# Wide picks of the sort made one step of four columns ahead, in eight buffers

## The chip, the cores and the metric

The kernel runs on one core of one Trainium2 chip. The metric is the device time of one launch in microseconds (us), of which three runs were taken before the change. TensorE is called PE here, VectorE DVE, ScalarE ACT, GpSimd POOL and SyncE SP, as the profile does.

## The reference, cut to what matters

A graph of 3125 nodes (128 features) and 100000 edges (src, dst, 64 attributes, a type out of 8). One plain message layer, then three relational layers over the same edges:

```
aggr = segment_sum((x @ W_lin + b_lin)[dst] + edge_attr @ W_edge + b_edge, src)
x = layernorm(x + relu(aggr))
for l in range(3):                       # relu after the first two
    sums = segment_sum(u[src], dst * 8 + edge_type)
    cnt  = segment_sum(1,      dst * 8 + edge_type)
    u = einsum(sums / max(cnt, 1), W[l]) + u @ root[l] + bias[l]
out = layernorm(x + u)
```

## The kernel before, in words

Before any feature is touched, the kernel ranks and sorts the 100000 edges on the chip. The change lies in the sort that gives every edge its slot for the relational layers. The edges lie in 784 columns of 128; a group is 16 columns, so there are 49 groups, and a group is worked in four steps of four columns.

The sort is one software pipeline over 51 turns of a loop, turn g = 0 to 50, on three engines at once. In turn g, PE (`sort_group`, with the helpers `turn_q`, `pair_keys`, `look_up`, `permute`) and ACT (`rank_group`) rank group g, and PE places group g - 2. One step of PE is, in this order: eight transposes that prepare the next step (`turn_q`, L892 and L894); then four columns, each with a `permute` of group g - 2 (two matmuls of 500 columns into the two banks that collect the sorted list) and a `look_up` of group g (four small matmuls); after the second column `pair_keys` (L901); at the end four matmuls of one column, whose semaphore `looked_up` tells DVE that the step is done. Line 803 is the helper `add` and line 806 the helper `whole`, so most matmuls carry one of these two lines.

A `permute` needs two one-hot operands from DVE: `pick_lo`, made once for a group, and a wide pick of 128 x 1000 bf16 for its column (`pick_hi`, L1419 and called "wide pick" below; there are 784). DVE works in order (`sort_picks`). In step b of turn g it does:

- `take_looked` (L1383): waits for PE's `looked_up` of the step before and multiplies what was looked up;
- in step 0, `place` (L1393 to L1405): from the looked-up values of group g - 1 the positions of its 16 columns, as `hi_f` and `lo_f`;
- four wide picks for this step of group g - 2, each of which waits until PE has used the same column's buffer of the step before (four buffers, semaphore `perm_used`);
- in step 1 `pick_lo` and the one-hots of the next group (`pick_ranked`), in steps 2 and 3 half of `pick_dst` each (all of these are L1229).

Beside this runs another piece of work: the edges' 64 attributes and three words of metadata are scattered to DRAM in rows, 98 chunks of eight indirect DMAs (784, L606), which POOL issues one after the other. ACT builds each chunk in one of four buffers (`build_rows`); chunk i waits until chunk i - 4 has left its buffer:

```
act.wait_ge(ea_in_sem[par], 32 * loaded + 32)
wait_used(act, scattered[b], 16 * CH * n)
```

The first 18 chunks are built before the sort begins. Of the other 80, ACT builds two at the start of each of the turns 0 to 39 (18 + 2g and 19 + 2g), ahead of its copies for that turn (`copy_table` and others), without which PE's `look_up` can't go on. When the 51 turns are over and all rows are scattered, SP begins to load the rows, and the rest of the kernel follows: edge sums, node sums and the three layers.

Of the kernel before, what the change touches and what calls it, by code (L numbers as in the profile page):

```python
# [26 lines left out]
BF16 = mybir.dt.bfloat16  # L27
I32 = mybir.dt.int32
ALU = mybir.AluOpType
# [14 lines left out]
def ds(start, size):  # L44
    return bass.ds(start, size)


def gnn_resnorm(nc, x, src, dst, edge_attr, edge_type, W_lin, b_lin, W_edge, b_edge, W1, root1, b1,
# [5 lines left out]
    COLS = -(-E // (P * CH * 2)) * CH * 2  # L54
# [31 lines left out]
    HI = NS * BLK  # L86
# [10 lines left out]
    GC = 16  # L97
    GROUPS = COLS // GC
    GB = GC // 4
# [11 lines left out]
    with ctx:  # L111
        def sb(name, shape, dt=F32):
            return ctx.enter_context(nc.sbuf_tensor(name, shape, dt))

        def sem(name):
            return ctx.enter_context(nc.semaphore(name))
# [9 lines left out]
        def words(tensor, start, size, dt=F32):  # L126
            return tensor[:, start:start + size] if dt == F32 else tensor[:, start:start + size].bitcast(dt)

        iota_h = sb("iota_h", [P, TA], F16)
# [53 lines left out]
        y_sb = sb("y_sb", [P, NW * R * D])  # L183
# [6 lines left out]
        at = SORT_AT  # L190
# [9 lines left out]
        at += 2 * GC * P  # L200
        bits_st = words(y_sb, at, GC * KEYBITS, F16).rearrange("p (b c k) -> p b c k", b=2, k=KEYBITS)
        at += GC * KEYBITS
        pairs_at = 2 * HALF - 2 * P
        block_j, block_r = words(y_sb, pairs_at - 2 * NS, NS), words(y_sb, pairs_at - NS, NS)
        iota2 = words(y_sb, pairs_at, 2 * P, F16).rearrange("p (d t) -> p d t", t=2)
        assert at <= pairs_at - 2 * NS
        at = 2 * HALF
# [11 lines left out]
        at = NB * CS  # L219
# [37 lines left out]
        at = 0  # L257

        def take(size, dt=F32):
            nonlocal at  # L260
            at += size
            assert at <= MID
            return words(mid, at - size, size, dt)
# [7 lines left out]
        mult = take(COLS)  # L271
# [5 lines left out]
        hi_f = take(2 * GC).rearrange("p (b c) -> p b c", b=2)  # L277
# [5 lines left out]
        later4 = take(2 * P, F16).rearrange("p (i m) -> p i m", i=4)  # L283
        sort_at = at
        pick_lo = take(GC * P, BF16).rearrange("p (b c m t) -> p b c m t", b=2, m=P, t=2)
        pick_hi = take(4 * HI // 2, BF16).rearrange("p (b m) -> p b m", b=4)
        picks_end = at
        at = sort_at
        started = take(TILES)[0:NW, :]
        at = sort_at  # L290
# [15 lines left out]
        prefix = take(NS)  # L306
        block_i, block_a, block_n = take(NS, I32), take(NS, I32), take(NS, I32)
        sort_end = max(at, picks_end)

        at = 0  # L310
        sums = take(NW * SUM)
# [8 lines left out]
        at = late  # L320
        rows = take(RB * BLK * D).rearrange("p (b f) -> p b f", b=RB)
        b_sel = take(2 * BLK * P).rearrange("p (b k m) -> p b k m", b=2, k=BLK)
        at = MID - TILES
# [29 lines left out]
        S = {n: sem(n) for n in names.split()}  # L353
# [29 lines left out]
        def wait_used(eng, semaphore, value):  # L383

            if not (isinstance(value, int) and value <= 0):
                eng.wait_ge(semaphore, value)
# [401 lines left out]
        def _(pe):  # L788
            pe.sem_inc(S["slots_used"], NB)
            pe.sem_inc(S["hist_used"], 2)  # L790
            pe.sem_inc(S["perm_used"], 4)
            pe.sem_inc(S["s_used"], 2)
            for name in ("term_added", "n_made", "n_turned"):
                pe.sem_inc(S[name], 2)
# [7 lines left out]
            def add(o, a, b):  # L802
                return nc.tensor.matmul(o, a, b, start=False, stop=False, skip_group_check=True)  # L803

            def whole(o, a, b):
                return nc.tensor.matmul(o, a, b, start=True, stop=True, skip_group_check=True)  # L806
# [34 lines left out]
            for q in range(2):  # L841
                m = whole(ps[:, 6 + q, 0:HT], ones[0:NW, :], started[:, q * HT:(q + 1) * HT])
# [28 lines left out]
            for rh in range(BLK):  # L871
                pe.wait_ge(S["a_started"], rh + 1)
                for q, bank in enumerate((0, 1, 7)):
                    m = add(ps[:, bank, 0:TA3], ones_h[0:F, :], started_a[:, rh % 2, q * TA3:(q + 1) * TA3])
# [46 lines left out]
            def permute(c, par, ci):  # L921
                pe.wait_ge(S["hi_picked"], c + 1)
                for q in range(2):
                    m = add(ps[:, q, 0:HI // 2], pick_lo[:, par, ci // 2, :, ci % 2],
                            pick_hi[:, ci % 4, q * HI // 2:(q + 1) * HI // 2])
                m.then_inc(S["perm_used"], 1)

            def sort_group(g, par, pair, g0):
# [106 lines left out]
            for l in range(3):  # L1035
                if l:
                    pe.wait_ge(S["h_made_act"], (ACC - DVE_BANKS) * l)
                for w in range(NW + 1):
# [6 lines left out]
                    if w:  # L1045
# [3 lines left out]
                        for q in range(2):  # L1049
                            m = whole(ps[:, 2 + 2 * ((w - 1) % 2) + q, :], kept_hT[:, (w - 1) * P:w * P],  # L1050
                                      w_rel[:, l, 512 * q:512 * (q + 1)])
# [49 lines left out]
        def _(dve):  # L1101
            dve.sem_inc(S["tile_added"], CH)
            dve.sem_inc(S["y_taken_dve"], 2)
            v = nc.vector
# [121 lines left out]
            def pick_of(o, values, n):  # L1226

                pairs = o.shape[1]
                return v.tensor_tensor(o, iota2[:, 0:n, :].unsqueeze(1).to_broadcast([P, pairs, n, 2]),  # L1229
                                       values.unsqueeze(2).to_broadcast([P, pairs, n, 2]), ALU.is_equal)  # L1230

            def in_pairs(values):
                return values.rearrange("p (c t) -> p c t", t=2)
# [136 lines left out]
            def pick_ranked(g, par):  # L1370
                v.tensor_copy(bits_st[:, par, :, :], key_bits[:, ds(g * GC, GC), :])
                pick_qf(g, par, "qf_picked")
# [8 lines left out]
            def take_looked(n, b, par):  # L1381
                dve.wait_ge(S["looked_up"], n + 1)
                v.tensor_tensor(looked[:, par, 4 * b:4 * b + 4, :].rearrange("p (c t) f -> p c t f", t=2),  # L1383
                                LOOKED[b % 2].rearrange("p (c t) f -> p c t f", t=2),
                                pick_f[par][:, 2 * b:2 * b + 2, :, :].rearrange("p c f t -> p c t f"),
                                ALU.mult).then_inc(S["mult_made"], 1)

            def place(g, par):
                def wait_step(k):
                    dve.wait_ge(S["pos_step"], 7 * g + k)  # L1390

                dve.wait_ge(S["mult_made"], GB * g + GB)
                v.tensor_reduce(pos_f[:, :], looked[:, par, :, :], AX.X, ALU.add).then_inc(S["pos_step"], 1)  # L1393
                wait_step(1)
                v.tensor_copy(pos_i[:, :], pos_f[:, :]).then_inc(S["pos_step"], 1)
                wait_step(2)
                v.tensor_scalar(pos_a[:, :], pos_i[:, :], 9, 2, ALU.arith_shift_right, ALU.logical_shift_left
                                ).then_inc(S["pos_step"], 1)
                v.tensor_scalar(pos_b[:, :], pos_i[:, :], BLK - 1, None, ALU.bitwise_and).then_inc(S["pos_step"], 1)
                v.tensor_scalar(pos_c[:, :], pos_i[:, :], 2, P - 1, ALU.arith_shift_right, ALU.bitwise_and  # L1400
                                ).then_inc(S["pos_step"], 1)
                wait_step(5)
                v.scalar_tensor_tensor(hi_f[:, par, :], pos_a[:, :], 1.0, pos_b[:, :], ALU.mult, ALU.add
                                       ).then_inc(S["pos_step"], 1)
                v.tensor_copy(lo_f[:, par, :, :], in_pairs(pos_c[:, :])).then_inc(S["pos_step"], 1)  # L1405

            def sort_picks(g, par, pair, g0):
                for b in range(GB):
                    if g0 >= 1 and (b == 0) and g0 <= GROUPS:
                        take_looked(GB * g - 1, GB - 1, 1 - par)  # L1410
                    if b and g0 < GROUPS:
                        take_looked(GB * g + (b - 1), b - 1, par)
                    if b == 0 and 1 <= g0 <= GROUPS:
                        place(g - 1, 1 - par)
                    if g0 >= 2:
                        for i in range(4):
                            c = GC * g + (4 * b + i - 2 * GC)
                            dve.wait_ge(S["perm_used"], c + 1)
                            v.tensor_scalar(pick_hi[:, i, :], iota_h[:, 0:HI], hi_f[:, par, 4 * b + i:4 * b + i + 1],  # L1419
                                            mult[:, ds(c, 1)], ALU.is_equal, ALU.mult).then_inc(S["hi_picked"], 1)  # L1420
                    if b == 1 and 1 <= g0 <= GROUPS:
                        dve.wait_ge(S["pos_step"], 7 * g)
                        wait_used(dve, S["perm_used"], GC * g + (4 - 2 * GC) if g0 >= 2 else 0)
                        pick_of(pick_lo[:, 1 - par, :, :, :], lo_f[:, 1 - par, :, :], P).then_inc(S["lo_picked"], 1)
                    if b == 1 and g0 < GROUPS - 1:
                        wait_used(dve, S["columns_used"], GB * g if g0 else 0)
                        pick_ranked(g + 1, 1 - par)
                    if b >= 2 and g0 < GROUPS - 1:
                        pick_dst(g + 1, 1 - par, b - 2)
# [5 lines left out]

            dve.wait_ge(S["perm_used"], COLS + 4)
            halves = slot_i[:, :].bitcast(F32).rearrange("p (q t) -> p q t", q=2)
            then(v.tensor_copy(halves, ps[:, 0:2, 0:HI // 2]))  # L1440
            bits(slot_j, slot_i, 16, ALU.logical_shift_right, P - 1, ALU.bitwise_and)
# [94 lines left out]
            for q in range(3):  # L1536
                m = v.tensor_copy(a_code[:, q * TA3:(q + 1) * TA3], ps[:, 5 + q, 0:TA3])
# [68 lines left out]
            for b in range(ACC):  # L1606
                n = min(512, NW * D - 512 * b)
                at = ds(512 * b, n)
# [11 lines left out]
            for w in range(NW):  # L1620
                at = h[:, w * D:(w + 1) * D]
# [27 lines left out]
```

## Time and profile before

| | |
|---|---|
| median of 3 runs | 5022.82 us (5019.01 to 5030.74) |
| the profiled execution's own time | 5020.19 us |
| its span | 5018.4 us |
| mean granted TensorE clock | 0.904 |
| busy: PE, DVE, POOL, ACT | 80%, 67%, 49%, 43% |
| wide picks (L1419) | 784, 384.1 us in all, 551 ns each |
| scatter DMAs (L606) | 784, 916.1 us in all, 1169 ns each |

The times of rows count from the span's start. "Busy" is time in which the engine had an instruction under way; "idle before ... <-" is idle time of the engine just before an instruction, with the instruction that ended it. The granted clock is a share of 2.4 GHz: 1.00 or 0.50 at any one moment.

### The profile page before, as it was taken

To read this page: it belongs to the slowest core of one execution; us is meant where nothing else is said; L and a number is where in the kernel's file an instruction comes from. 1 tells how busy PE (TensorE), PEld (TensorE's weight loads), DVE (VectorE), ACT (ScalarE), POOL (GpSimd) and SP (SyncE) were. 2 spreads that over 40 slices of the span, in tenths; PEclk is the share of its full clock that TensorE was granted. 3 is DMA by queue.
4 is the path that set the end of the run, shared out by engine and by line. 5 is a ranking of instruction groups with operands and counts; after the bars stand their busy time and mean duration, and the time that the engine had idled before them with its cause. 6 is when DMAs were issued, how large, how long until landed. Compare 5 with 4: busy or idle time off the path is not lost.

```text
span 5018.4 us, 118298 instructions
## 1 busy us (share of the span) xinstructions
PE 4026.0 (80%) x30835; PEld 3143.1 (63%) x30836; DVE 3343.5 (67%) x8053; ACT 2157.8 (43%) x5004; POOL 2442.9 (49%) x2369
## 2 busy tenths in 40 slices
PE   4588888888866665566678889999889999888997
PEld 2455555555545544445547777776777776777776
DVE  8847666666667777777745665665665765666667
ACT  0024444444421111111135555774555775555675
POOL 2877777777017777777710003770000773000575
PEclk9559888888988789988769999999999999999999
DMA  1111111111013233333214555773555773555676
GB/s 43 39 47 44 48 44 46 47 44 41 2 47 77 76 77 77 79 77 77 75 9 142 170 171 172 208 208 96 172 172 166 205 208 111 172 172 172 188 208 180
DMA packets 672518, 553.38 MB, mean 110 GB/s; under 512 B 158723, under 2 KB 584885, under 8 KB 672462
## 3 DMA queue, kind: packets, MB, share of 16 engines
q0 software_dynamic: 111712, 277.47, 19.6%
q1 hardware_dynamic: 560750, 275.24, 18.9%
q8 instruction: 26, 0.43, 0.0%
q14 instruction: 30, 0.25, 0.0%
HBM read 307.55 MB, written 244.94 MB: 110 GB/s over the span
## 4 chain that ended last, share of the span: by engine, by line
PE 55%; POOL 15%; issue 14%; DVE 10%; DMA 4%; DVEq 1%; ACT 0%; POOLq 0%; SPq 0%; ACTq 0%
PE ps L806 25%; PE ps L803 23%; POOL y_sb L617 13%; DMA mid<-msgs,block_idx 4%; PE ps L1062 4%; POOL mid L629 2%; DVE mid L1419 2%; DVE y_sb L1229 1%; DVE mid L1393 1%; PE ps L901 1%; DVE mid L1229 1%; DVE mid L1383 1%; DMA y_sb<-in_x_dram,idx_st 0%; DVE y_sb L1259 0%; PE ps L1028 0%
## 5 line engine op out<-in xcount | busy, mean ns | idle before, releaser
L803 PE MATMUL ps<-mid 128*128 128x128 f32 (+3 forms) x8452 | 1493.2, 311 | 251.6 <-DVE mid L1419 160.0
L641 ACT ACTIVATE mid<-ps 128x512 f32<-128x512 f16 (+4 forms) x2484 | 1085.0, 464 | 1204.1 <-PE ps L803 496.7
L629 POOL DMA_INDIRECT mid<-msgs,block_idx x750 | 716.5, 955 | 1746.3 <-DMA msgs<-mid 1499.5
L803 PEld LDWEIGHTS ps<-mid 128*128 128x128 f32 (+3 forms) x8452 | 911.6, 168 | 524.8 <-issue 278.4
L806 PE MATMUL ps<-y_sb,mid 128*128 x6552 | 945.8, 287 | 133.4 <-issue 130.2
L606 POOL DMA_INDIRECT slot_rows<-y_sb,row_st x784 | 916.1, 1169 | 269.4 <-issue 229.5
L617 POOL DMA_INDIRECT y_sb<-in_x_dram,idx_st x808 | 792.6, 981 | 475.2 <-issue 249.9
L806 PEld LDWEIGHTS ps<-y_sb,mid 128*128 128x128 f32 x6552 | 793.9, 191 | 259.1 <-issue 213.8
L1595 DVE TENSOR_SCALAR mid<-iota,slot_lo,slot_w 128x128 f32<-128x128 f32 x2250 | 666.5, 378 | 312.1 <-PE ps L803 301.9
L806 PE MATMUL ps<-y_sb 128*128 128x193 f32 x1616 | 413.1, 409 | 293.0 <-DVE mid L1521 188.2
L641 ACT ACTIVATE y_sb<-ps 128x512 bf16<-128x512 f16 (+2 forms) x375 | 205.1, 554 | 1002.3 <-PE ps L983 873.0
L1586 DVE COPY mid<-ps 128x512 f32<-128x512 f32 x411 | 284.9, 693 | 482.6 <-PE ps L806 482.6
L806 PEld LDWEIGHTS ps<-mid 100*128 100x128 f32 (+2 forms) x1884 | 369.7, 216 | 301.7 <-ACT mid L641 108.7
L806 PEld LDWEIGHTS ps<-y_sb 128*128 128x128 f32 x1616 | 335.1, 236 | 314.9 <-DVE mid L1521 238.8
L1578 DVE TENSOR_TENSOR mid<-iota_h,a_code 128x512 f16<-128x512 f16 x819 | 525.5, 683 | 0.0
L803 PE MATMUL ps<-y_sb 128*100 128x50 f16 (+2 forms) x3886 | 494.9, 250 | 12.5 <-DVE y_sb L1229 12.5
L806 PE MATMUL ps<-mid 100*128 100x50 f32 (+2 forms) x1884 | 446.9, 331 | 59.0 <-DVEq L1300 48.6
L641 ACT ACTIVATE mid<-zeros,slot_w 128x128 f32<-128x128 f32 x750 | 371.2, 495 | 206.7 <-PE ps L803 172.1
L1521 DVE TENSOR_TENSOR mid<-mid,ps 128x193 f32 x808 | 286.3, 354 | 196.8 <-PE ps L806 67.6
L1419 DVE TENSOR_SCALAR mid<-iota_h,mid 128x1000 bf16<-128x1000 f16 x784 | 384.1, 551 | 0.8 <-PE ps L803 0.8
L641 ACT ACTIVATE zeros<-iota,zeros 128x128 f32<-128x128 f32 x750 | 300.8, 401 | 106.1 <-DMA msgs<-mid 11.4
L1383 DVE TENSOR_TENSOR mid<-ps,y_sb 128x204 f32<-128x204 f32 x196 | 72.3, 369 | 378.3 <-PE ps L806 378.3
(243 smaller groups left out, 3504.5 us busy)
## 6 DMA issues: line engine op xcount, KB each, us to landing
msgs<-mid SPq DMA_DIRECT2D x819, 256.0 KB, 2.3
y_sb<-slot_rows SPq DMA_DIRECT2D x101, 268.0 KB
y_sb<-in_edge_attr_dram SPq DMA_DIRECT2D x54, 256.0 KB
y_sb<-in_x_dram,idx_st POOLq DMA_INDIRECT x808, 2.5
slot_rows<-y_sb,row_st POOLq DMA_INDIRECT x784
mid<-msgs,block_idx POOLq DMA_INDIRECT x750, 3.7
y_sb<-in_edge_attr_dram SPq DMA_DIRECT2D x44, 224.0 KB
mid<-in_L_gnn_W_dram SPq DMA_DIRECT2D x3, 512.0 KB
```

What stands on the lines that cost most here:

```text
L606: nc.gpsimd.indirect_dma_start(out=slot_rows, out_offset=bass.IndirectOffsetOnAxis(ap=row_st[:, b, k:k + 1], axis=0), in_=stage[:, b, PAY ...
L617: nc.gpsimd.indirect_dma_start(out=slots[b][:, k, 0:D], out_offset=None, in_=x, in_offset=bass.IndirectOffsetOnAxis(ap=idx_st[:, b, k:k + ...
L629: nc.gpsimd.indirect_dma_start(out=rows[:, s % RB, :], out_offset=None, in_=msg_blocks, in_offset=bass.IndirectOffsetOnAxis(ap=block_idx[: ...
L641: return nc.scalar.activation(o, i, func, **kw)
L803: return nc.tensor.matmul(o, a, b, start=False, stop=False, skip_group_check=True)
L806: return nc.tensor.matmul(o, a, b, start=True, stop=True, skip_group_check=True)
L1062: t = nc.tensor.transpose(A_TRN[par][:, P * k:P * (k + 1)], a_sel[:, b, k, :], ident_h[:, :])
L1419: v.tensor_scalar(pick_hi[:, i, :], iota_h[:, 0:HI], hi_f[:, par, 4 * b + i:4 * b + i + 1], mult[:, ds(c, 1)], ALU.is_equal, ALU.mult).the ...
L1521: v.tensor_tensor(to, to, ps[:, (k // 2) % 2, SUM * (k % 2):SUM * (k % 2 + 1)], ALU.add).then_inc(S["tile_added"], 1)
L1578: v.tensor_tensor(a_sel[:, b, :, :], iota1_h[:, :].unsqueeze(1).to_broadcast([P, BLK, P]), a_code[:, ds(g * BLK, BLK)].unsqueeze(2).to_bro ...
L1586: v.tensor_copy(a_out[:, b, :], ps[:, 2 + b, :]).then_inc(S["a_taken_dve"], 1)
L1595: m = v.tensor_scalar(b_sel[:, b % 2, k, :], iota[:, 0:P], slot_lo[:, ds(s * BLK + k, 1)], slot_w[:, ds(s * BLK + k, 1)], ALU.is_equal, AL ...
```

## The change

The wide picks get eight buffers in place of four: the four old ones in the tile `mid`, now as a list, and four more in a stretch of `y_sb` that is free during the sort. In step b DVE first makes the picks of step b + 1, before its `take_looked`; in step 3 it makes those of step 0 of the next turn. The semaphore counts are raised by four to match. PE's order, the number and shape of all instructions and everything on ACT, POOL and SP stay.

```diff
+        more_hi = [words(y_sb, at + b * HI // 2, HI // 2, BF16) for b in range(4)]
...
-        pick_hi = take(4 * HI // 2, BF16).rearrange("p (b m) -> p b m", b=4)
+        pick_hi = [take(HI // 2, BF16) for _ in range(4)]
...
+        pick_hi += more_hi
...
-            pe.sem_inc(S["perm_used"], 4)
+            pe.sem_inc(S["perm_used"], 8)
...
-                            pick_hi[:, ci % 4, q * HI // 2:(q + 1) * HI // 2])
+                            pick_hi[ci % 8][:, q * HI // 2:(q + 1) * HI // 2])
...
+            def pick_place(g, par, b):
+
+                for i in range(4):
+                    ci = 4 * b + i
+                    c = GC * g + (ci - 2 * GC)
+                    dve.wait_ge(S["perm_used"], c + 1)
+                    v.tensor_scalar(pick_hi[ci % 8], iota_h[:, 0:HI], hi_f[:, par, ci:ci + 1],
+                                    mult[:, ds(c, 1)], ALU.is_equal, ALU.mult).then_inc(S["hi_picked"], 1)
+
             def sort_picks(g, par, pair, g0):
                 for b in range(GB):
+                    if b < GB - 1 and g0 >= 2:
+                        pick_place(g, par, b + 1)
+                    if b == GB - 1 and 1 <= g0 <= GROUPS:
+                        pick_place(g + 1, 1 - par, 0)
                     if g0 >= 1 and (b == 0) and g0 <= GROUPS:
                         take_looked(GB * g - 1, GB - 1, 1 - par)
...
-                    if g0 >= 2:
-                        for i in range(4):
-                            c = GC * g + (4 * b + i - 2 * GC)
-                            dve.wait_ge(S["perm_used"], c + 1)
-                            v.tensor_scalar(pick_hi[:, i, :], iota_h[:, 0:HI], hi_f[:, par, 4 * b + i:4 * b + i + 1],
-                                            mult[:, ds(c, 1)], ALU.is_equal, ALU.mult).then_inc(S["hi_picked"], 1)
                     if b == 1 and 1 <= g0 <= GROUPS:
                         dve.wait_ge(S["pos_step"], 7 * g)
-                        wait_used(dve, S["perm_used"], GC * g + (4 - 2 * GC) if g0 >= 2 else 0)
+                        wait_used(dve, S["perm_used"], GC * g + (8 - 2 * GC) if g0 >= 2 else 0)
...
-            dve.wait_ge(S["perm_used"], COLS + 4)
+            dve.wait_ge(S["perm_used"], COLS + 8)
```

## Rows read from the trace of the kernel before

**Rows 1.** Busy time by stretch (us; busy time and instructions of each engine; clock).
```profile
core 0: us, PE busy (x) PEld busy (x) DVE busy (x) ACT busy (x) POOL busy (x), PEclk, DMA share, GB/s
411.80:1226.40 814.60, 696.62 (x6304) 469.66 (x6302) 553.86 (x1156) 390.41 (x1193) 645.77 (x555) 0.88 0.16 46
1226.40:1450.90 224.50, 191.52 (x1782) 129.16 (x1779) 150.46 (x325) 98.02 (x282) 27.03 (x26) 0.91 0.01 4
```

**Rows 2.** Waits, 411.8 to 1226.4: who waited for whom, us, times, longest.
```profile
DVE mid L1383 <- PE ps L806: 256.8, 116, 5.4
POOL slot_rows L606 <- issue: 161.8, 531, 0.3
PE ps L803 <- DVE mid L1419: 118.0, 130, 2.4
```

**Rows 3.** Timeline of PE in one turn: start, length, instruction, idle before.
```profile
910.35 0.41 PE L892 MATMUL ps<-ident_h,y_sb 128*100 128x128 f16 x4
911.39 0.39 PE L803 MATMUL ps<-mid 128*128 128x500 bf16 x1 [0.32 <-DVE mid L1419]
...
915.07 0.41 PE L892 MATMUL ps<-ident_h,y_sb 128*100 128x128 f16 x4
...
922.82 0.39 PE L803 MATMUL ps<-mid 128*128 128x500 bf16 x1 [2.23 <-DVE mid L1419]
```

**Rows 4.** Timeline of DVE in the same turn.
```profile
910.52 0.37 DVE L1383 TENSOR_TENSOR mid<-ps,y_sb 128x204 f32<-128x204 f32 x1 [0.50 <-PE ps L806]
910.81 2.04 DVE L1419 TENSOR_SCALAR mid<-iota_h,mid 128x1000 bf16<-128x1000 f16 x4
...
920.38 1.00 DVE L1393 TENSOR_REDUCE mid<-mid 128x16 f32<-128x816 f32 x1
...
922.22 2.10 DVE L1419 TENSOR_SCALAR mid<-iota_h,mid 128x1000 bf16<-128x1000 f16 x4
```

**Rows 5.** Busy time in a stretch at full clock, after the last scatter.
```profile
1330.50:1388.60 58.10, 48.81 (x498) 32.78 (x496) 43.05 (x94) 26.93 (x78) 0.00 (x0) 1.00 0.00 0
```

**Rows 6.** POOL by line: 411.8 to 1239, then 299.8 to 321, then 839.7 to 915.3.
```profile
L606 POOL DMA_INDIRECT slot_rows<-y_sb,row_st x565 | 656.7, 1162 | 172.2 <-issue 164.6 <-ACT y_sb L641 7.6
...
L606 POOL DMA_INDIRECT slot_rows<-y_sb,row_st x16 | 16.3, 1017 | 4.9 <-issue 4.6 <-ACT row_st L641 0.3
...
L606 POOL DMA_INDIRECT slot_rows<-y_sb,row_st x49 | 61.9, 1263 | 14.9 <-issue 14.6 <-ACT y_sb L641 0.3
```

**Rows 7.** Timeline before the sort: POOL's first DMA of chunk 1, ACT's build of chunk 4.
```profile
112.10 1.59 POOL L606 DMA_INDIRECT slot_rows<-y_sb,row_st  x1 [0.30 <-issue]
...
113.11 0.75 ACT L641 ACTIVATE y_sb<-y_sb 128x512 f32<-128x512 f32 x2 [8.70 <-DMA slot_rows<-y_sb,row_st]
```

**Rows 8.** Timeline: chunk 22 starts; chunk 97 is built; chunk 96 starts.
```profile
366.61 0.97 POOL L606 DMA_INDIRECT slot_rows<-y_sb,row_st  x1 [1.88 <-ACT row_st L641]
...
1226.49 0.74 ACT L641 ACTIVATE y_sb<-y_sb 128x512 f32<-128x512 f32 x2
...
1238.95 0.97 POOL L606 DMA_INDIRECT slot_rows<-y_sb,row_st  x1 [0.30 <-issue]
```

**Rows 9.** Timeline: the last `place`, the last wide picks, PE's first instruction behind the sort.
```profile
1450.92 1.00 DVE L1393 TENSOR_REDUCE mid<-mid 128x16 f32<-128x816 f32 x1
...
1458.49 10.89 DVE L1419 TENSOR_SCALAR mid<-iota_h,mid 128x1000 bf16<-128x1000 f16 x24
...
1469.88 2.74 PE L799 MATMUL ps<-zeros 128*128 128x512 f32 x6
```

**Rows 10.** Timeline of PE in turn 2, which ran at a granted clock of 0.50.
```profile
368.47 1.02 PE L803 MATMUL ps<-mid 128*128 128x500 bf16 x2 [1.93 <-DVE mid L1419]
...
375.03 0.65 PE L892 MATMUL ps<-ident_h,y_sb 128*100 128x128 f16 x4
```

**Rows 11.** Timeline: a long scatter DMA on POOL, and DVE's `pick_lo` just before it.
```profile
604.40 3.52 POOL L606 DMA_INDIRECT slot_rows<-y_sb,row_st  x1 [0.30 <-issue]
...
604.34 1.21 DVE L1229 TENSOR_TENSOR mid<-y_sb,mid 128x2048 bf16<-128x2048 f16 x1
```

More of the change, by code:

```diff
@@ L202, in gnn_resnorm @@
         at += GC * KEYBITS
+        more_hi = [words(y_sb, at + b * HI // 2, HI // 2, BF16) for b in range(4)]
+        at += 2 * HI
         pairs_at = 2 * HALF - 2 * P
```

## The prediction

> **What bounds the kernel now.** I went from the page's slices and groups, which place the 784 wide picks between 368 and 1469 us, to the busy times of that stretch, then to the waits in it, then to the timelines of PE, DVE and POOL for one turn. Outside the sort nothing changes, so only these 1100 us count.
>
> From turn 4 to turn 39 (the 35 turns that begin with `build_rows` at 411.8 and end at 1226.4) a turn takes 814.6 / 35 = 23.27 us, and the next ten 22.45 each [rows 1]. In the first of these stretches PE is busy 696.6 us and waits 118.0 us for wide picks: together all of the 814.6 [rows 1, 2]. So PE is the pace-maker, and wide picks are all that it waits for. The timelines show why. PE's step ends, DVE does `take_looked`, then its first wide pick, then PE goes on with the next `permute`; PE has eight transposes in the meantime and then stands for 0.32 us. In the step that holds `place` the first wide pick begins 1.84 us after `place` does, and PE stands 2.23 us [rows 3, 4]. Three short gaps and a long one make 3.2 us a turn; the waits say 118.0 / 35 = 3.4.
>
> The reader should also see what a turn is without these gaps. In a stretch at full clock PE has 498 instructions; a turn has 6304 / 35 = 180, so this is 2.77 turns, and its 48.81 busy us are 17.6 a turn [rows 1, 5]. In the long stretch a turn's busy time is 696.6 / 35 = 19.9; the other 2.3 are matmuls at the lower clock (mean 0.88), which PE falls to once in most turns.
>
> Nearly as long as the sort's path runs another one. Between 411.8 and 1239 POOL issues 565 scatter DMAs, with 656.7 us busy and 172.2 us between them, which is the same 0.30 us of issue for each: 1.467 us a DMA and no pause, so 23.47 us for the 16 of a turn [rows 2, 6]. The sort and the scatter go at the same pace by coincidence. They are tied: ACT builds two chunks ahead of the copies that PE needs, and for each it waits until the chunk four earlier has landed. Before the sort one sees this wait end: the build of chunk 4 begins 1.01 us after POOL has begun with chunk 1, that is, when chunk 0 is out [rows 7].
>
> **The change part by part.** *The picks.* Their number and shape stay, and DVE has room: 553.9 / 35 = 15.8 busy us a turn [rows 1]. A pick for step b + 1 needs only buffers of step b - 1, which PE has left before DVE gets there. The four picks of one step take 2.04 to 2.10 us [rows 4] and now lie beside PE's step before. `take_looked` is queued behind them, but PE needs its result two steps later only, and `place` feeds picks three steps later. So both gaps go: 3.4 us, and 17.6 remain. What is late next for PE alone is DVE, 1.8 us shorter. With less idling the drops of the clock should go too; this I count inside the 17.6, and only where the scatter doesn't hold. Cover: if DVE falls behind, PE waits as now, and a turn returns to 21.
>
> *Where the scatter holds, turns 2 to 39.* A sort of 17.6 us a turn outruns POOL by almost 6. From about turn 6 the wait in `build_rows` ends last in each turn, ACT's copies stand behind it, and PE behind these. The second build of turn 39 (chunk 97) then begins 1.0 us after POOL has begun chunk 94. POOL waits last at 366.6 us, before chunk 22 [rows 8], and issues from there without pause: 72 chunks are 36 turns of 23.47 us, to 1211.5, so this build begins at 1212.5. Now it does at 1226.5 [rows 8]: **14 us** are won of some 200. The distance between build and scatter says the same: chunk 96 starts 12.6 us behind its build [rows 8], and this can grow to some 22, not more. Everything hangs on POOL's price for a DMA, which the change might shift, since POOL's longer DMAs go with DVE's work. Bounds: 1.325 us just before the sort's load sets in, 1.567 in the dearest stretch of some length [rows 6]; that is 21.2 and 25.1 a turn, or 96 us won and 44 us lost. I take the mean, 1.467, as DVE's work per turn is unchanged.
>
> *After the last build.* Turns 39 to 48 now take 1450.9 - 1226.5 = 224.4 us [rows 8, 9]. Nothing of POOL or of the builds holds them. At 17.6 they take 176; I put 180, for DVE at 15.8 of 17.6 leaves little for ill-timed waits: **44 us** won (bounds 0 and 48).
>
> *The end of the sort.* From the last `place` to PE's next instruction it is 19.0 us [rows 9]. DVE then has `place` (1.84), `pick_lo` (1.2) [rows 4, 11] and, with two steps of picks done ahead, 24 wide picks at 10.89 / 24 = 0.454, then 0.5 for the last `permute` [rows 9]: 14.4, so **4.5 us** won.
>
> Eight buffers, other addresses and raised counts cost no instruction. All behind the sort moves up whole: the scatter's last chunk lands long before the sort ends, as now.
>
> Sum: 14 + 44 + 4.5 = 62.5 us. The profiled execution took 5020.2, so 4957.7; it lies 2.6 below the median of the runs shown, on which I put the forecast: **4960**.
>
> **The rivals.** *A, the scatter gets cheaper.* Near 1.325 us a DMA the wait eases: 96 + 44 + 4.5, about 4875. For it speaks that POOL's price has a low state; against it that DVE's blocking work per turn stays.
>
> *B, slower: the scatter gets dearer.* A DMA that began 0.06 us after `pick_lo` took 3.52 us, where 0.97 is the usual length [rows 8, 11]: it lay blocked through DVE's whole chain of one-hots. When ACT waits for POOL in every turn, the two engines run in a fixed phase, and the same DMA may be hit each time. One more such hit a turn is 2.55 us, 36 times 92: 5020 - 62 + 92, about 5050. From 1.576 us a DMA on (62.5 / 576 above 1.467) the change loses. Against it: even the dearest stretch shows 1.567.
>
> The Trainium skill, "SBUF — State Buffer", section "Who interferes with whom", says that DVE and GpSimd exclude each other from a shared port for a whole instruction, and that issue order decides who blocks, which speaks for B. It names `tensor_scalar`, the wide picks' kind, as the one that holds up descriptors, and not `tensor_tensor`; here the long DMA met `tensor_tensor`. If each of 16 wide picks held POOL for its 0.454 us, a turn's scatter would be 21.2 + 7.3 = 28.5; it is 23.47 with the same picks, so the trace doesn't bear that part out.
>
> *C, PE's gaps come back in another place,* behind `take_looked` or ACT's copies. Then only the scatter's 14 us and little more are won: about 5006 to 5012.
>
> *D, the scatter doesn't hold.* With 17.6 from turn 2 on, turn 39 would begin 366 + 37 x 17.6 = 1017: some 209 + 48, about 4763. POOL without pause at 1.467 speaks against it.
>
> *E, slower by the clock.* In the scatter's stretch PE will stand up to 5.9 us at a time. At the lower clock the way from the first `permute` to the next step is 375.03 - 368.47 = 6.56 us against 915.07 - 911.39 = 3.68 [rows 3, 10], so a turn would be 17.6 x 1.78 = 31; if PE stayed there for 36 turns, 36 x 7.8 = 280 us more, about 5250. But at 31 PE would no longer stand, and it held full clock for 58 us of such work [rows 5]. "TensorE: Matmul & The Clock Gate" of the Trainium skill, section "HAM oscillation", describes such a cycle of waits and cold bursts; one drop a turn, as now, fits inside POOL's 23.47.
>
> **How the numbers follow.** Chances: forecast 0.62, A 0.12, B 0.10, C 0.10, D 0.03, E 0.03. The forecast's own range is 4920 to 5000 (1.40 to 1.54 us a DMA). To hold 8 in 10, it reaches down to half of A and up over C and the milder half of B: 4885 to 5018. What can be told from no change here is 0.2%, 10 us. Faster: the forecast, A, D and 0.06 of C, 0.83; same: the rest of C and 0.04 of B, 0.08; slower: 0.06 of B and E, 0.09.
>
> **What would show it.** Right: PE's wait for L1419 almost gone; a new wait of ACT on the scatter's DMA in turns 6 to 39, some 5 us each, and turns of about 23.5; POOL without pause; from turn 40 turns of 17.6 to 18 at full clock; the sort's end near 1407. Wrong: turns under 22 while the scatter runs (A, D); a POOL DMA above 1.55 (B); turns of 21 after the scatter (C); a granted clock near 0.5 in the sort (E).

## The result, and the profile after

The changed kernel takes 4906.8 us (median of 4 runs, 4905.6 to 4913.4) against 5020.9 for the kernel before: a ratio of 0.9772, 95% interval 0.9760 to 0.9783. The forecast was 4960, the range 4885 to 5018. The direction and the mechanism are as forecast; the gain is 114 us where 62 were expected, so the time lies below the forecast's own range (4920 to 5000). All times are medians; one run of the kernel with step 0's picks put back (5039.3 us) fell into a slower state of the chip and is left out.

By line numbers, the changed kernel's wide pick is L1416, `take_looked` L1386, the one-hots L1232, the scatter DMA L609, `add` L806 and `whole` L809.

Busy time by stretch, as in [rows 1], with the end of the sort as a third row:

```profile
411.80:1166.20 754.40, 668.65 (x6249) 451.86 (x6248) 573.96 (x1150) 389.52 (x1180) 587.63 (x548) 0.90 0.17 48
1166.20:1341.40 175.20, 174.88 (x1780) 120.19 (x1781) 151.96 (x317) 96.96 (x279) 33.81 (x31) 0.98 0.02 6
1341.40:1357.00 15.60, 14.92 (x66) 5.09 (x64) 14.77 (x34) 0.00 (x0) 0.00 (x0) 1.00 0.01 1
```

In the second row PE is busy 174.9 of 175.2 us: after the last build it hardly waits, and its ten turns take 17.5 us each (22.45 in [rows 1]). In the first row a turn takes 754.4 / 35 = 21.55 us, and PE still idles 86 us in all. The waits of that stretch say for whom:

```profile
POOL slot_rows L609 <- issue: 166.8, 547, 0.3
DVE mid L1416 <- PE ps L806: 141.9, 122, 4.3
PE ps L809 <- ACT mid L644: 81.6, 34, 4.5
ACT y_sb L644 <- DMA slot_rows<-y_sb,row_st: 69.8, 27, 4.0
```

PE's wait for wide picks, 118.0 us in [rows 2], is no longer in the list; the wide picks now wait for PE. In its place PE waits for ACT, and ACT for the scatter's DMA, from turn 7 on, 0.2 to 4.0 us at a time. One such wait in the timeline of ACT, at turn 39, with POOL's first DMA of chunk 94 behind it:

```profile
1165.53 0.75 ACT L644 ACTIVATE y_sb<-y_sb 128x512 f32<-128x512 f32 x2 [4.01 <-DMA slot_rows<-y_sb,row_st]
...
1164.52 0.97 POOL L609 DMA_INDIRECT slot_rows<-y_sb,row_st  x1 [0.30 <-issue]
```

The build begins 1.01 us after chunk 94, as before the sort in [rows 7]. It is the build of chunk 97, which in [rows 8] begins at 1226.5: 61 us earlier, not 14. POOL by line, from 411.8 to 1187, against the first row of [rows 6]:

```profile
L609 POOL DMA_INDIRECT slot_rows<-y_sb,row_st x563 | 604.9, 1074 | 171.7 <-issue 171.3 <-ACT row_st L644 0.3
```

POOL has no pause here, and a DMA costs (604.9 + 171.7) / 563 = 1.379 us and not 1.467. Where POOL last waited longer than its 0.30 us of issue, first in the changed kernel (at chunk 22), then in the kernel before (at chunk 24):

```profile
369.51 0.96 POOL L609 DMA_INDIRECT slot_rows<-y_sb,row_st  x1 [1.65 <-ACT row_st L644]
```

```profile
391.91 0.97 POOL L606 DMA_INDIRECT slot_rows<-y_sb,row_st  x1 [4.02 <-ACT row_st L641]
```

The end of the sort, as in [rows 9]:

```profile
1341.45 1.00 DVE L1396 TENSOR_REDUCE mid<-mid 128x16 f32<-128x816 f32 x1
...
1355.76 2.74 PE L802 MATMUL ps<-zeros 128*128 128x512 f32 x6
```

That is 14.3 us where 14.4 were worked out. The three parts: 61.0 up to the build of chunk 97, 224.4 - 175.9 = 48.5 in the ten turns behind it, 4.7 at the end; together 114, which is what PE's first instruction behind the sort has moved (1469.9 to 1355.8).

So two questions were left: is it really the scatter that holds the sort up to turn 39, and why did a scatter DMA, of which nothing was changed, become 0.088 us cheaper?

### The profile page after: what moved, and what is told of

Read it like the earlier page. It is cut to its first block, busy times and chain, and to the rows that moved or that the text cites. A ratio compares the mean times of both kernels' runs of the same rounds, so it can differ in the third digit from the quotient of the medians.

```text
span 4905.1 us, 118298 instructions
## 1 busy us (share of the span) xinstructions
PE 3998.8 (82%) x30835; PEld 3134.4 (64%) x30836; DVE 3368.4 (69%) x8053; ACT 2159.3 (44%) x5004; POOL 2391.5 (49%) x2369
## 4 chain that ended last, share of the span: by engine, by line
PE 49%; POOL 24%; issue 16%; DVE 5%; DMA 5%; DVEq 1%; ACT 1%; POOLq 0%; ACTq 0%; SPq 0%
PE ps L809 25%; PE ps L806 17%; POOL slot_rows L609 11%; POOL y_sb L620 10%; PE ps L1065 4%; DMA mid<-msgs,block_idx 3%; POOL mid L632 3%; DMA y_sb<-in_x_dram,idx_st 1%; DVE mid L1531 1%; DVE y_sb L1262 0%; PE ps L897 0%; DVE y_sb L1232 0%; PE ps L1031 0%; DVE mid L1605 0%; PE ps L895 0%
## 5 line engine op out<-in xcount | busy, mean ns | idle before, releaser
L806 PE MATMUL ps<-mid 128*128 128x128 f32 (+3 forms) x7668 | 1236.1, 300 | 88.7 <-DMA mid<-msgs,block_idx 31.6
L806 PEld LDWEIGHTS ps<-mid 128*128 128x128 f32 (+3 forms) x7668 | 857.5, 175 | 318.7 <-issue 263.9
L809 PE MATMUL ps<-y_sb,mid 128*128 x6552 | 946.4, 288 | 132.8 <-issue 130.4
L609 POOL DMA_INDIRECT slot_rows<-y_sb,row_st x784 | 863.2, 1101 | 270.5 <-issue 236.9
L809 PEld LDWEIGHTS ps<-y_sb,mid 128*128 128x128 f32 x6552 | 794.7, 191 | 258.7 <-issue 211.7
L809 PE MATMUL ps<-y_sb 128*128 128x193 f32 x1616 | 423.5, 417 | 291.3 <-DVE mid L1531 187.3
L1596 DVE COPY mid<-ps 128x512 f32<-128x512 f32 x411 | 284.9, 693 | 482.2 <-PE ps L809 482.2
L809 PEld LDWEIGHTS ps<-mid 100*128 100x128 f32 (+2 forms) x1884 | 351.4, 208 | 388.7 <-ACT mid L644 213.7
L809 PE MATMUL ps<-mid 100*128 100x50 f32 (+2 forms) x1884 | 444.7, 329 | 145.8 <-ACT mid L644 90.0
L809 PEld LDWEIGHTS ps<-y_sb 128*128 128x128 f32 x1616 | 346.9, 244 | 310.9 <-DVE mid L1531 240.4
L806 PE MATMUL ps<-y_sb 128*100 128x50 f16 (+2 forms) x3886 | 494.8, 250 | 12.6 <-DVE y_sb L1232 12.6
L1416 DVE TENSOR_SCALAR mid<-iota_h,mid 128x1000 bf16<-128x1000 f16 x392 | 213.0, 562 | 161.6 <-PE ps L806 159.1
L1065 PE MATMUL ps<-ident_h,mid 128*128 128x128 f16 x3276 | 318.0, 220 | 4.8 <-DVE mid L1588 4.6
```

The lines of the kernel that those rows point to most:

```text
L609: nc.gpsimd.indirect_dma_start(out=slot_rows, out_offset=bass.IndirectOffsetOnAxis(ap=row_st[:, b, k:k + 1], axis=0), in_=stage[:, b, PAY ...
L1065: t = nc.tensor.transpose(A_TRN[par][:, P * k:P * (k + 1)], a_sel[:, b, k, :], ident_h[:, :])
L1416: v.tensor_scalar(pick_hi[ci % 8], iota_h[:, 0:HI], hi_f[:, par, ci:ci + 1], mult[:, ds(c, 1)], ALU.is_equal, ALU.mult).then_inc(S["hi_pic ...
L1596: v.tensor_copy(a_out[:, b, :], ps[:, 2 + b, :]).then_inc(S["a_taken_dve"], 1)
```

## Experiments

Each is an edit of the changed kernel if nothing else is said. "Price" is POOL's busy and idle time for a scatter DMA, from 411.8 to 1187 us of the one profiled execution of each kernel; a "long" DMA takes over 2.5 us.

**Twelve chunk buffers for the scatter in place of four.** The eight new ones lie in parts of `y_sb` that are free in the sort. Of the edit only the main lines are shown; ACT's loop is also unrolled to six turns, so that each buffer has a fixed place in it. The next kernel has the same edit.

```diff
+    SB = 12
...
-        scattered = [sem(f"scattered{i}") for i in range(NB)]
+        scattered = [sem(f"scattered{i}") for i in range(SB)]
...
-            in_turns(pool, EC, scatter, NB)
+            in_turns(pool, EC, scatter, SB)
```

> The changed kernel with 12 chunk buffers for the scatter in place of 4, so ACT's build of a chunk waits for the chunk 12 earlier. Theory S: the sort may run eight chunks, four turns of 22 us, further ahead of the scatter; the last build comes 88 us earlier, turns are 18 us until the new distance is used up, and the time is 4815 to 4830 us; the scatter itself ends within 20 us of where it does now. Rival (the wait in the builds only shows what PE or DVE need anyway): 4900 to 4910 us.

Measured: 4820.0 us (4814.0 to 4826.3), ratio to the kernel before 0.9601 (0.9585 to 0.9617). ACT's wait for the scatter, from 411.8 to 1064 us, and POOL's line to 1187:

```profile
ACT y_sb L651 <- DMA slot_rows<-y_sb,row_st: 10.0, 5, 4.0
```

```profile
L616 POOL DMA_INDIRECT slot_rows<-y_sb,row_st x560 | 605.9, 1082 | 170.8 <-issue 170.2 <-ACT row_st L651 0.6
```

The wait is gone up to turn 33, where the new distance is used up, and comes back in five of the last builds. The last build begins at 1075.2 us, 90 us earlier (88 were forecast), and the time is 87 us less, at a price of 1.387; the scatter ends at 1210.4 us, against 1209.2. So the scatter's pace and the distance of its buffers are what held the sort.

**The same twelve buffers in the kernel before.**

> The kernel before with 12 chunk buffers for the scatter. Theory S (the wait in the builds ends last only once the picks are made ahead): no change, 5010 to 5030 us. Rival (the scatter held the kernel before too): 60 to 90 us faster.

Measured: 5009.8 us, ratio 0.9987 (0.9976 to 0.9999): 0.2 us under the expected stretch, and a gain of at most 0.24%, whose cause is open. The rival's 60 to 90 us are refuted. The same distance is worth 87 us with the picks made ahead and next to nothing without: in the sort of the kernel before the wait stood in the code and never ended last. Unforeseen is the price: 1.498, with 24 long DMAs, the dearest of all kernels. It costs no time here, since the scatter doesn't hold this kernel; why it rose isn't known.

**Step 0's picks behind `place` again.**

```diff
-                    if b < GB - 1 and g0 >= 2:
+                    if 1 <= b < GB - 1 and g0 >= 2:
                         pick_place(g, par, b + 1)
-                    if b == GB - 1 and 1 <= g0 <= GROUPS:
-                        pick_place(g + 1, 1 - par, 0)
...
                         place(g - 1, 1 - par)
+                    if b == 0 and g0 >= 2:
+                        pick_place(g, par, 0)
+                        pick_place(g, par, 1)
```

Step 1's picks stay one step ahead, but now stand behind step 0's and so behind `take_looked` too.

> One part undone: the picks of step 0 are made behind place, as before, so PE's long gap of some 2.2 us a turn comes back; steps 1 to 3 stay one step ahead. Theory S (the scatter holds turns 6 to 39, so a turn has some 4 us to spare there): the gap costs only in the ten turns after the last build, 17.5 to about 20, and PE alone would need some 20 us a turn where the scatter needs 22: 4925 to 4940 us. Rival (a turn is PE's work everywhere): 47 turns times 2.3 to 3 us, 5015 to 5045 us.

Measured: 4963.2 us (three runs, 4950.7 to 4984.1), ratio 0.9890 (0.9851 to 0.9929). Both stretches were missed, the first by 23 us. Busy time up to the last build and in the ten turns after it, then the waits of the first stretch:

```profile
411.80:1178.00 766.20, 679.00 (x6275) 462.42 (x6274) 549.86 (x1141) 387.80 (x1180) 600.08 (x546) 0.89 0.16 48
1178.00:1386.50 208.50, 185.08 (x1797) 126.35 (x1796) 151.06 (x326) 98.89 (x284) 34.41 (x31) 0.93 0.02 5
```

```profile
PE ps L806 <- DVE mid L1416: 82.4, 34, 2.5
...
ACT y_sb L644 <- DMA slot_rows<-y_sb,row_st: 15.6, 6, 3.9
```

PE waits 2.4 us a turn for step 0's pick, and the granted clock after the last build is 0.93 and not 0.98. The last build, which no longer waits, begins at 1179.1 us, and the ten turns behind it take 20.7 us each. Up to the last build a turn takes 21.9 us, about what the scatter needs there (16 x 1.403 = 22.4, with three long DMAs), and ACT waits for the scatter only in six of its last builds; so PE's own turn sets the pace for the most part. I had put PE's turn at 20 and left the clock out. What stands: up to the last build the gap costs 14 us over 35 turns, in the ten turns behind it 31.

**Eight pick buffers, but the picks in their old place.**

```diff
                         place(g - 1, 1 - par)
+                    if g0 >= 2:
+                        pick_place(g, par, b)
```

> Eight buffers (half of them in the other tile), but the picks in their old place: take_looked, place, four picks for this step. Theories O and L: nothing changes, 5010 to 5030 us, POOL at 1.45 to 1.48 us a DMA with DMAs of over 2.5 us. Rival A (the address of the new buffers eases POOL): the time stays near 5020, since PE's gaps set it, but POOL's DMA falls to 1.38 us or so.

Measured: 5024.4 us, ratio 0.9999 (0.9989 to 1.0008), price 1.455, 14 long DMAs up to 1239 us. The eight buffers and their address do nothing by themselves.

**The order within a step.** Three kernels move DVE's work within a step and leave the picks one step ahead. In the changed kernel the order is picks, `take_looked` (and `place`), one-hots. First, picks behind `take_looked` and `place`:

```diff
-                    if b < GB - 1 and g0 >= 2:
-                        pick_place(g, par, b + 1)
...
                         place(g - 1, 1 - par)
+                    if b < GB - 1 and g0 >= 2:
+                        pick_place(g, par, b + 1)
```

> The picks stay one step ahead in eight buffers, but come behind take_looked and place in each step, so that four wide picks again stand directly ahead of the chain of one-hots (pick_lo, copy, two picks). Theory O (the order on DVE set POOL's price): scatter DMAs of over 2.5 us come back (17 in the kernel before, none in the changed one), the price goes from 1.376 to 1.44 to 1.47 us a DMA, the 36 turns that the scatter holds get 36 to 54 us longer: 4940 to 4960 us. Theory L (the lock-step of ACT and POOL set it, whatever the order): 1.37 to 1.38 us a DMA and 4900 to 4915 us. Both: ACT waits for the scatter, turns after the last build stay at 17.4 to 18 us.

Measured: 4953.2 us, ratio 0.9856 (0.9840 to 0.9873), price 1.467, and 16 long DMAs up to 1210 us. ACT waits for POOL here too (28 times up to 1160 us), so the lock-step (L) isn't the reason; twelve chunk buffers, where there is no lock-step for most of the time, agree with that. Taken alone this run would have confirmed theory O.

Then `take_looked` last (picks, one-hots, `take_looked`):

> The changed kernel with another order in each DVE step: picks for the next step, then the one-hots, then take_looked (and place). The wide picks stand directly ahead of the one-hots, but now each of them may wait for PE. Theory O1 (a wide pick directly ahead of the chain is enough to push a scatter DMA into it): DMAs of over 2.5 us, 1.43 to 1.47 us a DMA, 4935 to 4960 us. Theory O2 (it takes four picks back to back behind take_looked): no such DMAs, 1.36 to 1.40 us, 4900 to 4920 us.

Measured: 4905.9 us, ratio 0.9773 (0.9756 to 0.9789), price 1.375, no long DMA. A wide pick directly ahead of the one-hots isn't what costs; O1 falls.

Then the picks last (`take_looked`, one-hots, picks):

> The changed kernel with the order take_looked, place, one-hots, and last the picks for the next step. Nothing wide stands directly ahead of the one-hots, though the picks come behind take_looked. Theories O1 and O2: no DMA over 2.5 us, 1.36 to 1.40 us a DMA, 4900 to 4925 us. Rival (any order with the picks behind take_looked is dear): 1.44 to 1.47 us, 4935 to 4960 us.

Measured: 4946.0 us, ratio 0.9856 (0.9839 to 0.9872), price 1.443, and yet no long DMA. This is the rival's case: O1 and O2 both fall. The long DMAs, of which I had made the whole story, are only one form that the dear state takes. POOL's lines of the three, in this order:

```profile
L609 POOL DMA_INDIRECT slot_rows<-y_sb,row_st x529 | 615.0, 1163 | 161.3 <-issue 161.0 <-ACT row_st L644 0.3
```

```profile
L609 POOL DMA_INDIRECT slot_rows<-y_sb,row_st x565 | 604.5, 1070 | 172.2 <-issue 171.6 <-ACT row_st L644 0.6
```

```profile
L609 POOL DMA_INDIRECT slot_rows<-y_sb,row_st x538 | 612.2, 1138 | 164.0 <-issue 164.0
```

Read as a loop, the changed kernel and the last of the three have the same order (`take_looked`, one-hots, picks), and one is cheap and the other dear. What differs is the wait of a pick: ahead of `take_looked` DVE reaches the picks while PE is still at the step whose buffers they take, and each waits for its column; behind `take_looked` PE has left all four, and they run back to back. That gave theory W.

**Sixteen pick buffers.** The order of the changed kernel is untouched; only no pick waits any more.

```diff
+        pick_hi += [words(y_sb, low_at + b * HI // 2, HI // 2, BF16) for b in range(8)]
...
-            pe.sem_inc(S["perm_used"], 8)
+            pe.sem_inc(S["perm_used"], 16)
```

> The changed kernel, its order untouched, with 16 buffers for the wide picks in place of 8, so that no pick waits for PE's column any more and the four of a step run back to back. Theory W (POOL is cheap where each wide pick waits for a column of PE, so that DVE pauses between them, and dear where they run back to back, in whichever order): 1.43 to 1.47 us a DMA and 4935 to 4960 us, slower than with eight. Rival (the place of the picks ahead of take_looked makes it cheap): 1.36 to 1.39 us and 4900 to 4915 us.

Measured: 4941.6 us (4938.3 to 4944.9), ratio to the kernel before 0.9840 (0.9824 to 0.9856): more buffers made the kernel 35 us slower. DVE's timeline over one step, first of the changed kernel, then with sixteen buffers:

```profile
869.90 1.22 DVE L1232 TENSOR_TENSOR y_sb<-y_sb,mid 128x2048 f16<-128x2048 f16 x1
871.03 1.15 DVE L1416 TENSOR_SCALAR mid<-iota_h,mid 128x1000 bf16<-128x1000 f16 x2
872.79 1.25 DVE L1416 TENSOR_SCALAR mid<-iota_h,mid 128x1000 bf16<-128x1000 f16 x2 [0.61 <-PE ps L806]
873.95 0.36 DVE L1386 TENSOR_TENSOR mid<-ps,y_sb 128x204 f32<-128x204 f32 x1
```

```profile
869.96 1.22 DVE L1235 TENSOR_TENSOR y_sb<-y_sb,mid 128x2048 f16<-128x2048 f16 x1
871.09 2.03 DVE L1419 TENSOR_SCALAR mid<-iota_h,mid 128x1000 bf16<-128x1000 f16 x4
874.01 0.37 DVE L1389 TENSOR_TENSOR mid<-ps,y_sb 128x204 f32<-128x204 f32 x1 [0.88 <-PE ps L812]
```

The same instructions in the same order, begun within 0.1 us of the same moment, here with the picks in the old buffers in both kernels; only DVE's pause lies between the picks in the one and behind them in the other. POOL's DMAs in that stretch, in the same order of kernels:

```profile
870.85 1.11 POOL L609 DMA_INDIRECT slot_rows<-y_sb,row_st  x1 [0.30 <-issue]
872.26 0.97 POOL L609 DMA_INDIRECT slot_rows<-y_sb,row_st  x1 [0.30 <-issue]
```

```profile
870.18 1.83 POOL L612 DMA_INDIRECT slot_rows<-y_sb,row_st  x1 [0.31 <-issue]
872.32 1.20 POOL L612 DMA_INDIRECT slot_rows<-y_sb,row_st  x1 [0.30 <-issue]
```

And the whole stretch:

```profile
L612 POOL DMA_INDIRECT slot_rows<-y_sb,row_st x541 | 611.9, 1131 | 164.9 <-issue 164.9
```

A price of 1.436. Up to 1160 us, the DMAs that ran beside wide picks and no other DVE instruction took 1.10 us in the mean (135 of them), against 0.97 in the changed kernel (150) and 1.07 in the kernel before (124). The place of the eight new buffers can't be the main reason: beside the picks of steps 0 and 1, whose buffers are the old eight, a DMA took 1.36 and 1.27 us in the mean (1.20 and 1.04 in the changed kernel), beside those in the new buffers 1.03 and 1.20 (0.97 and 1.16).

Over all kernels:

| kernel | do picks wait for PE's columns? | price, us | time, us |
|---|---|---|---|
| before (1.467 up to 1239 us, [rows 6]) | no | 1.472 | 5020.9 |
| before, twelve chunk buffers | no | 1.498 | 5009.8 |
| old place, eight buffers | no | 1.455 | 5024.4 |
| ahead, behind `take_looked` | no | 1.467 | 4953.2 |
| ahead, picks last | no | 1.443 | 4946.0 |
| ahead, sixteen buffers | no | 1.436 | 4941.6 |
| ahead, step 0 not | in two steps of four | 1.403 | 4963.2 |
| changed, twelve chunk buffers | yes | 1.387 | 4820.0 |
| changed | yes | 1.379 | 4906.8 |
| ahead, `take_looked` last | yes | 1.375 | 4905.9 |

All ten agree with theory W. Nine were known when it was made; only the sixteen buffers tried it with a forecast set down first. It separates dear from cheap and doesn't explain the spread among the dear ones (1.436 to 1.498). Why a pause of DVE between its picks lets POOL through better isn't settled: it was not tried which access of POOL's DMA meets which instruction of DVE.

## Why the prediction was right, and where its size was off

The direction and the path came as forecast. The size did not: of the 114 us, 47 more than the forecast 14 came up to the last build, 4.5 more than 44 behind it, 0.2 more at the end. The time lies in the stated range only because that was stretched towards rival A.

- *PE's gaps go.* Right: the wait for wide picks left the list, and where nothing else holds, a turn is 17.5 us (forecast 17.6 for PE alone, 180 us for ten turns, measured 175.9). Rival C's turns of 21 didn't come.
- *The scatter holds turns 6 to 39.* Right, and shown by the twelve chunk buffers. The new wait of ACT on the DMA, the 1.01 us between chunk and build, and POOL without pause were all named in advance. The waits are smaller than the 5 us named (27 of them, 69.8 us in all), and the turns shorter than 23.5: 22.0 us where the scatter holds, from the build of chunk 35 at 482.2 us to that of chunk 97. Rival D's 4763 needed a sort that isn't held.
- *The scatter's price.* This is the term that was mis-sized: "I take the mean, 1.467, as DVE's work per turn is unchanged". The work was, but not its spacing. From chunk 22 (369.5 us) to chunk 94 (1164.5) the 576 DMAs took 1.380 us each, 50 us less than at 1.467; as they began 2.9 us later than the 366.6 counted from, 47 us of it are won. Rival A had this direction, with a price of 1.325 and a chance of 0.12. Its sign, turns under 22 while the scatter runs, is met by the stretch as a whole (21.55) and just missed where the scatter holds (22.0); the time is nearer to A's 4875 than to the forecast. I had written down that POOL's longer DMAs go with DVE's work, but also that a pick needs only buffers "which PE has left before DVE gets there". That step was wrong: in this stretch wide picks into `mid` alone waited 122 times for PE's columns, 141.9 us in all, and these waits are what spread the picks. The reading that POOL waits last at 366.6 us in the kernel before was wrong, too: it waits once more, 4.0 us, at 391.9.
- *The end of the sort.* 4.7 us for 4.5.
- *Rival B.* The 3.52 us DMAs of [rows 11] vanished instead of becoming the rule; with other orders the dear state does come (1.436 to 1.467), but not beyond the kernel before (1.472). Only the kernel before with twelve chunk buffers is dearer (1.498), and none reaches the 1.576 from which the change would lose.
- *Rival E.* The granted clock in the scatter's stretch is 0.90 (0.88 in [rows 1]), after it 0.98. Short falls to a granted clock of 0.50 remain up to the last build, 20 of 6.8 or 10.2 us in 35 turns, no more than the one a turn that was named.
- *The page that was drawn on.* The Trainium skill, "SBUF — State Buffer", section "Who interferes with whom", says that issue order decides who blocks. The sixteen buffers fit that: the same instructions in the same order, issued at other moments, gave 1.436 us a DMA and not 1.379. Which of the two engines blocked the other, no run here shows.

## What to carry to other kernels

When the wait that bounds a loop is removed, work out the pace of every other engine that is tied to the loop by a buffer, and by how much the loop may run ahead of it: that distance and the other engine's pace set 61 us of the 114 won here, only the 53 behind the last build followed from the wait removed alone, and a deeper buffer was worth another 87 us. Here POOL's price went with how DVE's instructions were spaced, so a price from the trace of before held only as long as the spacing did. More buffers are not always better: in this kernel a wait that cost nothing on its own engine went with a faster neighbour.

## What the runs showed of the hardware that I had not expected

An indirect DMA took 0.97 us on POOL when no DVE instruction ran beside it (90 of them in the kernel before up to 1160 us). Its mean went from 1.07 to 1.13 us when the four wide picks of a step ran without a pause in place of with pauses, at the same count and order.

In the kernel before, 17 DMAs took 2.8 or 3.5 us. All of them began either 0.05 to 0.07 or 0.78 us after `pick_lo` did, and all ended 3.56 to 3.59 us after its start, whenever they had begun; those that began 0.5, 0.9 or 1.2 us after it took 1.55, 1.18 and 0.97. The common end fits a DMA that is blocked until DVE's chain of one-hots is through, but no run shows what would block it.
